# Attention: high and low parts of the negated maxima made on GpSimd, transposed by VectorE two maxima later; quantising in four pieces

### Which function is being tuned?

```python
k_eff1 = w[0] * k1 + w[1] * k2
k_eff2 = w[2] * k1 + w[3] * k2
attn = (einsum(q1, k_eff1) + einsum(q2, k_eff2)) * scale
attn = softmax(attn, axis=-1)          # exp(attn - max), over its sum
out  = einsum('bhqk,bhkd->bhqd', attn, v)
```

```python
scale = clip(mean(abs(w_latent), axis=1), 1e-05, None)
tern  = clip(round(w_latent / scale), -1.0, 1.0)
w     = tern * scale                   # in effect
```

### Which lines change?

The cast to the high part and the subtraction for the low part move from VectorE to GpSimd. VectorE transposes a group's parts after it has reduced two maxima of the next group, waiting for the low part first; the last group is transposed after the last maximum. GpSimd now copies the values of units 0 and 1 at the start, then takes, unit by unit, the two groups of maxima, in units 0 and 1 a quarter of the weight quantising after each group, then the copy of the next unit's values, and in odd units from 3 on the multiplication of finished heads. The DMA queue waits for the last quantising step instead of a copy of the values before it writes into the scratch that quantising uses.

```diff
--- before.py
+++ after.py
@@ -466,6 +466,8 @@
         self.rows = [self.wf[:, k] for k in range(FK)] + [self.wp[:, k] for k in range(DK)]
         self.f_loaded, self.p_loaded, self.small_loaded, self.mags, self.steps = (
             sem(n) for n in ("wf_loaded", "wp_loaded", "lowrank_loaded", "ffn_mags", "ffn_steps"))
+        self.counted = Count(self.steps)
+        self.quantised = 4 + 3 * (FK * D + DK * FH) // D
 
     def load(self, sp):
         fb, wf, wp, u, v, gate, wo = self.inputs
@@ -483,19 +485,21 @@
                 act.wait_ge(self.mags, r)
             nc.scalar.activation(scratch[:, 0:w.shape[-1]], w, ACT.Abs, accum_out=self.sc[:, 0, r:r + 1]).then_inc(self.mags, 1)
 
-    def quantise(self, nc, pool, above):
-
-        sc, steps = self.sc, Count(self.steps)
+    def quantise(self, nc, pool, above, quarter):
+
+        sc, steps = self.sc, self.counted
 
         def step(ins):
             steps.mark(ins)
             steps.wait(pool)
-        pool.wait_ge(self.mags, self.NR)
-        for a, b, n in ((0, FK, D), (FK, self.NR, FH)):
-            step(nc.gpsimd.tensor_scalar(sc[:, 1, a:b], sc[:, 0, a:b], 1.0 / n, 1e-5, ALU.mult, ALU.max))
-        for k, f in ((2, 0.5), (3, -0.5)):
-            step(nc.gpsimd.tensor_scalar(sc[:, k], sc[:, 1], f, None, ALU.mult))
-        for r, w in [(r, w[:, n:n + D]) for r, w in enumerate(self.rows) for n in range(0, w.shape[-1], D)]:
+        if quarter == 0:
+            pool.wait_ge(self.mags, self.NR)
+            for a, b, n in ((0, FK, D), (FK, self.NR, FH)):
+                step(nc.gpsimd.tensor_scalar(sc[:, 1, a:b], sc[:, 0, a:b], 1.0 / n, 1e-5, ALU.mult, ALU.max))
+            for k, f in ((2, 0.5), (3, -0.5)):
+                step(nc.gpsimd.tensor_scalar(sc[:, k], sc[:, 1], f, None, ALU.mult))
+        blocks = [(r, w[:, n:n + D]) for r, w in enumerate(self.rows) for n in range(0, w.shape[-1], D)]
+        for r, w in blocks[quarter * len(blocks) // 4:(quarter + 1) * len(blocks) // 4]:
             up = above[:, 0:D]
             times = (sc[:, 1, r:r + 1], ALU.mult) if r < FK else (None,)
             step(nc.gpsimd.tensor_scalar(up, w, sc[:, 2, r:r + 1], times[0], ALU.is_gt, *times[1:]))
@@ -1853,6 +1857,7 @@
     LOADS = (2 + 2 * QC) * len(PAIR_Q)
     AHEAD = HG * QH
     LEAD = 12
+    TURN = 2
     WPARTS = 2
     PART = BANK // WPARTS
 
@@ -1872,17 +1877,9 @@
                 dve.wait_ge(max_done, MAXES * u + t + 1)
                 nc.vector.tensor_reduce(mx[:, u % RING, h * QT + q:h * QT + q + 1], ps[:, b:b + 2].rearrange("p a n -> p (a n)"), AX, ALU.max, negate=True).then_inc(red_done, 1)
 
-            def negated_rows(u, qc):
-
-
-                found = mx[:, u % RING].rearrange("p (y x b q) -> p y x b q", y=2, b=QC, q=QH)[:, :, :, qc]
-                hi, lo = (nmp[:, qc, :, a].rearrange("p y (x q) -> p y x q", q=QH) for a in range(PARTS))
-                n = QC * u + qc + 1
-                dve.wait_ge(red_done, MAXES * u + AHEAD * (qc + 1))
-                nc.vector.tensor_copy(hi.bitcast(F32R), found).then_inc(nm_hi, 1)
-                dve.wait_ge(nm_hi, n)
-                nc.vector.tensor_tensor(lo.bitcast(F32R), found, hi, op=ALU.subtract).then_inc(nm_lo, 1)
-                dve.wait_ge(nm_lo, n)
+            def turn_rows(u, qc):
+
+                dve.wait_ge(nm_lo, QC * u + qc + 1)
                 if u > 0:
                     dve.wait_ge(row_loaded[(u - 1) % RING], 16 * ROWS * (QC * ((u - 1) // RING) + qc + 1))
                 nc.vector.transpose(nmT[:, qc], nmp[:, qc].rearrange("p y a m -> p (y a m)")).then_inc(nm_turned, 1)
@@ -1892,8 +1889,10 @@
                     reduce(u, t)
                     if u % 2 == 1 and u > 1 and t == 2 * LEAD:
                         invert_sums(dve, u // 2 - 1)
-                    if (t + 1) % AHEAD == 0:
-                        negated_rows(u, t // AHEAD)
+                    groups, past = divmod(MAXES * u + t + 1, AHEAD)
+                    if groups > 0 and past == TURN:
+                        turn_rows((groups - 1) // QC, (groups - 1) % QC)
+            turn_rows(UNITS - 1, QC - 1)
 
         @block.scalar
         def _(act):
@@ -1928,7 +1927,21 @@
                 nc.gpsimd.memset(KQ[RING - 1][HALF * y + 32:HALF * (y + 1), 0].rearrange("p h n -> p (h n)").bitcast(F32), 1.0).then_inc(ones_ready, 1)
             pool.wait_ge(ones_ready, 2)
             pool.wait_ge(ready, 1)
-            for u in range(UNITS):
+
+            def negated_rows(u, qc):
+
+
+                found = mx[:, u % RING].rearrange("p (y x b q) -> p y x b q", y=2, b=QC, q=QH)[:, :, :, qc]
+                hi, lo = (nmp[:, qc, :, a].rearrange("p y (x q) -> p y x q", q=QH) for a in range(PARTS))
+                n = QC * u + qc + 1
+                pool.wait_ge(red_done, MAXES * u + AHEAD * (qc + 1))
+                if u > 0:
+                    pool.wait_ge(nm_turned, QC * (u - 1) + qc + 1)
+                nc.gpsimd.tensor_copy(hi.bitcast(F32R), found).then_inc(nm_hi, 1)
+                pool.wait_ge(nm_hi, n)
+                nc.gpsimd.tensor_tensor(lo.bitcast(F32R), found, hi, op=ALU.subtract).then_inc(nm_lo, 1)
+
+            def values(u):
                 if u > 0:
                     pool.wait_ge(vo_ready, KT * u)
                 if u > 1:
@@ -1937,14 +1950,19 @@
                 for kt in range(KT):
                     nc.gpsimd.tensor_copy(VO[:, u % 2, kt, :, 0:HD],
                                           V[:, KT * (b + 1) + kt, HG * HD * g:HG * HD * (g + 1)].rearrange("p (h c) -> p h c", h=HG)).then_inc(vo_ready, 1)
-                if u == 1:
-                    ffw.quantise(nc, pool, kept)
-                if u > 3 and u % 2 == 0:
-                    pool.wait_ge(vo_ready, KT * (u + 1))
-                    weigh_heads(pool, u // 2 - 2)
-                    pool.wait_ge(weighed, PIECES * (u // 2 - 1))
-            pool.wait_ge(vo_ready, KT * UNITS)
-            weigh_heads(pool, UNITS // 2 - 2)
+            for u in range(2):
+                values(u)
+            for u in range(UNITS):
+                for qc in range(QC):
+                    negated_rows(u, qc)
+                    if u < 2:
+                        ffw.quantise(nc, pool, kept, QC * u + qc)
+                if 0 < u < UNITS - 1:
+                    values(u + 1)
+                if u > 2 and u % 2 == 1:
+                    pool.wait_ge(vo_ready, KT * min(u + 2, UNITS))
+                    weigh_heads(pool, (u - 3) // 2)
+                    pool.wait_ge(weighed, PIECES * ((u - 1) // 2))
 
         @block.sync
         def _(sp):
@@ -1985,7 +2003,7 @@
                 if u + 1 < UNITS:
                     rows(u + 1, 0)
                 if u == 2:
-                    sp.wait_ge(vo_ready, KT * 3)
+                    sp.wait_ge(ffw.steps, ffw.quantised)
                 if u > 0 and u % 2 == 0:
                     spread_inverses(sp, u // 2 - 1)
             heads(UNITS - 1)
```

### What does the profiler show before the change?

One profiled execution on the slowest core, in us unless ns is written; L12 is line 12 of the kernel. 1 busy time (PEld: TensorE's weight loads), 2 busy tenths in 40 slices (PEclk: granted clock), 3 DMA queues, 4 the chain that ended last, 5 costly groups with the idle time before them and its releaser, 6 DMA issues. The chain is left out here.

```text
span 1744.6 us, 40230 instructions
## 1 busy us (share of the span) xinstructions
PE 1527.0 (88%) x14142; PEld 1006.2 (58%) x14144; DVE 1184.2 (68%) x2319; ACT 979.9 (56%) x2029; POOL 419.2 (24%) x617
## 2 busy tenths in 40 slices
PE   5979999999999999998789975999794489999990
PEld 4843333333333333334678874888683189999980
DVE  6768999999999999941478848654558922222225
ACT  2425888888888888882154521444232055555543
POOL 3148001010110101000103325422212045555540
PEclk9966999999999999997899985999897589999995
DMA  5942223223233323010100001233208632222218
GB/s 180 292 157 38 45 45 58 45 57 61 49 69 53 61 52 64 9 21 20 14 0 1 1 14 50 78 102 94 76 0 288 196 114 71 69 72 70 69 61 289
DMA packets 122967, 135.24 MB, mean 78 GB/s; under 512 B 29301, under 2 KB 93833, under 8 KB 122697
## 3 DMA queue, kind: packets, MB, share of 16 engines
q1 hardware_dynamic: 110056, 107.60, 24.3%
q0 software_dynamic: 7584, 20.72, 3.6%
q10 hardware_dynamic: 5184, 4.98, 0.8%
HBM read 92.23 MB, written 36.04 MB: 74 GB/s over the span
## 5 line engine op out<-in xcount | busy, mean ns | idle before, releaser
L1873 DVE TENSOR_REDUCE mx<-ps 128x1 f32<-128x1024 f32 x512 | 611.2, 1218 | 23.2 <-PE ps L2004 19.0
L1916 ACT ACTIVATE PR<-ps 128x512 f32<-128x512 f32 x1024 | 557.2, 599 | 100.5 <-PE ps L2049 46.9
L2004 PE MATMUL ps<-KQ 48*128 48x512 f32 x1024 | 391.5, 465 | 10.7 <-PEq L249 6.0
L2049 PE MATMUL ps<-KQ 50*128 50x512 f32 x1024 | 380.6, 451 | 0.0
L2033 PE MATMUL ps<-PR,VO 128*32 128x256 f32 x4096 | 330.6, 395 | 9.2 <-ACT PR L1916 8.7
L2049 PEld LDWEIGHTS ps<-KQ 50*128 50x128 f32 x1024 | 156.7, 187 | 217.2 <-ACT PR L1916 200.0
L2033 PEld LDWEIGHTS ps<-PR,VO 128*32 128x32 f32 x4096 | 81.1, 108 | 196.1 <-ACT PR L1916 98.0
L2004 PEld LDWEIGHTS ps<-KQ 48*128 48x128 f32 x1024 | 160.3, 194 | 30.3 <-DVE mx L1873 24.0
L1760 PEld LDWEIGHTS ps<-e_xinT,e_w 128*128 128x128 f32 x1264 | 155.0, 194 | 5.8 <-issue 1.8
L1760 PE MATMUL ps<-e_xinT,e_w 128*128 128x128 f32 x1264 | 155.7, 277 | 1.1 <-ACT e_xinT L1692 1.1
L1750 PE MATMUL ps<-eW,e_hiddenT 128*128 x632 | 149.3, 379 | 0.0
(11 more groups left out here) (273 smaller groups left out, 2069.6 us busy)
## 6 DMA issues: line engine op xcount, KB each, us to landing
qk_parts<-parts SPq DMA_DIRECT2D x8, 2048.0 KB, 7.9
TB<-toeplitz_lines SPq DMA_DIRECT2D x32, 512.0 KB, 6.5
KQ<-qk_parts SPq DMA_DIRECT2D x96, 128.0 KB, 4.8
KQ<-qk_parts SPq DMA_DIRECT2D x192, 64.0 KB, 2.4
eW<-in_L_ffn_W SPq DMA_DIRECT2D x16, 512.0 KB, 6.8
eW<-in_L_ffn_W SPq DMA_DIRECT2D x8, 1024.0 KB, 12.3
e_got<-expert_outputs SPq DMA_DIRECT2D x16, 512.0 KB, 9.5
X<-in_L_attn_x SPq DMA_DIRECT2D x8, 512.0 KB, 4.7
```

Source lines behind the costliest of these rows:

```text
L1873: nc.vector.tensor_reduce(mx[:, u % RING, h * QT + q:h * QT + q + 1], ps[:, b:b + 2].rearrange("p a n -> p (a n)"), AX, ALU.max, negate=Tr ...
L1916: nc.scalar.activation(PR[:, kt % 2, h], ps[:, st_bank(u, s)], ACT.Exp).then_inc(exp_done, 1)
L2004: made = nc.tensor.matmul(ps[:, max_bank(u, t) + k], of_tile(queries(u % RING), h, q), kq[half(h, KROWS), 0, h % HR, k * BANK:(k + 1) * BA ...
L2049: nc.tensor.matmul(ps[:, st_bank(u, s)], kq[half(h, AROWS), 0, h % HR, kt * P:(kt + 1) * P], queries(u % RING)[half(h, AROWS), qc, h % HR] ...
```

### What were the times without the change?

| | us |
|---|---|
| median of three runs | 1747.04 |
| lowest and highest run | 1740.47, 1750.1 |
| span of the profiled execution | 1744.6 |
| TensorE matmul busy, whole span | 1527.0 (88%) |
| VectorE busy, whole span | 1184.2 (68%) |
| ScalarE busy, whole span | 979.9 (56%) |
| GpSimd busy, whole span | 419.2 (24%) |
| stretch 300 to 500 us: PE, DVE, ACT, POOL busy | 197.30, 194.08, 175.65, 14.10 of 200 |

### What happened to the run time?

Change in run time: -0.33%.

The changed kernel took 1740.41 us, the median of 20 runs (1734.78 to 1748.67), against 1747.11 us for the kernel before in 20 runs beside it. The ratio is 0.9967, 95% interval 0.9953 to 0.998. That is 5.8 us of 1747 (0.0033 x 1747), with 3.5 to 8.2 us in the interval. The profiled execution took 1745.76 us, in the upper part of the 20, so its span of 1744.0 us says nothing of the gain; the attention inside it does.

What follows compares the result with a forecast made beforehand. TensorE was taken to set the pace in the steady attention, with VectorE nearly full too. Gains of 4.6 us over some 31 groups and 0.4 us at the start summed to 5 us, giving 1742.3 us, range 1735 to 1749.

Steps and rivals of the forecast that it cites:

- Only the part beyond the slack counts: VectorE's hold once a group: of about 0.6 us small work, 0.15 us reaches TensorE; the remaining 0.45 us is slack.
- The number of groups: Steady attention: TensorE's 0.15 us wait goes in each of some 31 groups, 4.6 us in all.
- The transposition two maxima later fits: VectorE in the steady attention: the transposition left to it, about 0.2 us two maxima later, fits in the 0.45 us slack.
- Both operations: GpSimd's two small operations: about 0.25 us each, inside the two maxima's 2.4 us.
- The start: Start of attention, no second product between: VectorE paces the maxima, which gives another 0.4 us.
- GpSimd's access: Way to end slower: GpSimd's access slows VectorE; 0.5 us more a group, about 1763 us; slower had chance 0.07.
- GpSimd late with a group: GpSimd behind quantising or awaiting inverse sums, VectorE waits in order: 0.5 us more a group, about 1763 us; slower 0.07.

### Why was the prediction right, and what it missed?

The prediction was 1742.3 us, 5 us below the kernel before, and 1740.4 us were measured, a gain of 5.8 us (ratio 0.9967, interval 0.9953 to 0.998, that is 3.5 to 8.2 us).

**The main cause.** In the kernel before VectorE did a cast, a subtraction and a transposition in one go behind every 16th maximum and so freed a pair of PSUM banks late; TensorE, which sets the pace, waited 0.15 us for it. The change takes that wait away: the two matmuls that stood 0.15 us apart stand 0.01 us apart, and the group of 16 maxima takes 20.11 us instead of 20.27. Over the 29 groups from the 48th to the 512th maximum the profiles show 583.2 us against 588.4, that is 5.2 us: 4.6 from the wait (29 x 0.16) and 0.6 from the collisions told of below.

**Only the part beyond the slack counts: right.** The prediction let 0.15 us of about 0.6 us of small work on VectorE reach TensorE and called the other 0.45 us slack. Here a hold is the time from the start of the 16th reduction to the start of the next one, small work included. With the hold made 0.42 us longer by cast and subtraction done twice, TensorE's wait rose from 0.15 to 0.58 us and the group to 20.68 us. With the transposition put straight behind the 16th maximum, where VectorE must wait 0.60 us for GpSimd, the hold was 1.95 us from start to start instead of 1.82, the group 20.40 us, and the gain was lost (ratio to before 1.0019, 0.9995 to 1.0043). So giving work to another engine was worse than useless while the result was wanted at once. With all three operations left on VectorE and only set two maxima apart, the group was 20.11 us and the ratio 0.996 (0.9937 to 0.9983): the place between the reductions is the cause, and the work that went to GpSimd is not.

**The number of groups: two too many, made up for by a size.** The prediction counted some 31 groups at 0.15 us, 4.6 us. The profiles show 29 at 0.16 us, 4.6 us as well. Of the other two, the first is counted again in the prediction's separate term for the start, judged below. In the second nothing was to be gained: TensorE's granted clock was 0.50 of the full one there, a step of one maximum took 2.16 us, and the reduction behind the hold started 2.16 us after the one before it in both kernels. That both products come out the same is chance.

**The transposition two maxima later fits: right.** In the profile GpSimd's cast (198 ns) and subtraction (223 ns) are done 1.8 us before VectorE comes to the transposition, which is 0.20 us long and leaves no trace in TensorE's steps of 1.23 us. Both operations were forecast at 0.25 us.

**The start: size right, ground half wrong.** The prediction gave 0.4 us to the first 28 maxima because VectorE paces them. From the start of the writing of ones into VO to the end of the 28th maximum the profiles show 37.28 us before and 36.92 after, 0.36 us. But VectorE waits 0.17 us for TensorE in every pair there, and with all three operations left on VectorE and spread the 28 maxima took 36.91 us too: here as well the place counts and not the work, and each small piece fits into one of these waits. What is longer is paid for: with cast and subtraction twice this hold grew by 1.07 us and the 28 maxima by 1.08 us (38.36).

**What it missed.** It named GpSimd's access only as a danger of the change. It was a cost of the kernel before: there GpSimd's multiplication of heads fell three times on VectorE's small operations, stretched the subtraction from 0.17 us to 0.34 to 0.45 us and once the cast to 0.24 us, and with the slack spent all of it went to TensorE (groups of 20.42 to 20.54 us, 0.68 us in all). GpSimd's new order puts that work elsewhere. That wasn't needed for the gain: with the three operations spread on VectorE and GpSimd's old order nine of them were stretched, to 0.23 to 0.48 us, and the groups still took 20.11 us. The Trainium skill, SBUF — State Buffer, section "Who interferes with whom", says that a VectorE instruction with two inputs in SBUF contends with a GpSimd instruction that reads SBUF, and that a tensor_reduce on trn2 never does. The traces agree for these two: the stretched subtraction has two SBUF inputs and met a multiplication that reads SBUF, while the reductions, which here read PSUM, kept 1.22 us throughout. The cast, with one input in SBUF, was stretched as well, so not every stretch needs two inputs.

**GpSimd late with a group: did not come true, and was a real danger.** The strongest way to end slower was GpSimd being behind. With the quantising in one piece behind the first group VectorE stood 27.4 us at one transposition and the kernel ended 23 us above before. The four pieces are what keeps the change from that: each took 11.4 to 15.2 us and was over before the next group of 16 maxima was.

**What stays open.** With GpSimd's new order alone, all three operations at once on VectorE and groups of 20.27 us, the kernel was timed twice, at 0.9975 (0.9952 to 0.9997) and 0.9976 (0.9962 to 0.9991) of before, 4 us faster. The trace accounts for 0.6 us of it, the collisions above (587.8 us for the 29 groups against 588.4). Its attention was shorter by more, 3.4 us in the second profile, but 2.7 us of that go with TensorE's granted clock, which rose 6.4 us earlier there. No pattern ties this rise to the order: counted from the writing of ones into VO, it came after 54 and 49 us in the two profiles of the new order alone, after 60 us both in the changed kernel and with the transposition at once, and, with GpSimd's old order, after 56 us in the kernel before, 66 us with the operations spread and 46 us with cast and subtraction twice.

In the timed runs, too, part of the gain goes with the clock. Their mean granted clock was 0.9163 and 0.9178 with the new order alone, beside 0.9145 and 0.9161 for the kernel before. If a straight line of time on clock with a common slope is laid through the runs of both kernels, gains of 2.1 and 2.9 us remain (each give or take 1.9 and 1.6). The spread kernel, with GpSimd's old order, also ran at a higher clock than the kernel before beside it (0.9171 to 0.9145), so the clock is not plainly the order's doing. By such a line its gain is 3.9 us, give or take 1.6. So a gain of some 2 us of the order is neither placed nor ruled out, and the full change's 5.8 us is not split to the last microsecond between bank and order. The bank's part is what the traces show, 29 times 0.16 us, or 4.6 us.

### What carries over to other kernels?

When the engine that sets the pace is served through a small ring of buffers, look at the longest hold of the serving engine between two services, not at its busy time: here a hold of 1.65 us from start to start, 0.45 us more than a service, was free, and what three longer holds had above it was paid in full. Small side work is best cut into pieces and set between services; that gave the whole per-group gain without a second engine. If it is given to another engine, take the result some services later, and see that this engine has nothing long ahead of it in its queue.

### What did the runs show of the hardware?

**The granted clock rises at another moment in each run.** While the first maxima are made the clock is at 0.50 (1.2 GHz). It rose to 1.00 (2.4 GHz) at about 159 us in the profile of before, 164 us in the changed kernel's, 159 us and 152 us in the two of the new order alone, and 170 us in that of the spread operations. At the low level a step of one maximum takes 2.16 us, at the high one 1.23 us, so each microsecond of delay costs 0.43 us ((2.16 - 1.23) / 2.16). The spread kernel:

```profile
169.13 1.23 DVE L1873 TENSOR_REDUCE mx<-ps 128x1 f32<-128x1024 f32 x1 [0.94 <-PE ps L2011]
170.76 5.01 DVE L1873 TENSOR_REDUCE mx<-ps 128x1 f32<-128x1024 f32 x4 [0.40 <-PE ps L2011]
```

In these five profiles the first part of the attention took 66.8 to 73.8 us, and at this price the moments of the rise account for its differences to within 0.2 us. That is more than the change is worth, so single spans can't judge it. The Trainium skill, TensorE: Matmul & The Clock Gate, section What's actually happening, says that a gate passes half or all of the clock's pulses by how busy TensorE has lately been; the two levels seen here agree with it. What released the clock the traces don't show: in the kernel before TensorE was counted as busy for all of the 5 us from 150 to 155, at the low level, as it was behind the rise.

**Behind one long hold the granted clock fell.** In the kernel with cast and subtraction twice, one multiplication of heads fell on all four small operations (0.38 to 0.39 us each, lines below, VectorE). The reductions stood 3.07 us apart, and between 360 and 365 us the granted clock fell to 0.50, where it stayed till about 382 us; the group, from the start of its predecessor's 16th reduction to that of its own, took 30.33 us instead of 20.68.

```profile
355.16 1.23 DVE L1873 TENSOR_REDUCE mx<-ps 128x1 f32<-128x1024 f32 x1 [0.34 <-PE ps L2005]
356.42 0.39 DVE L1883 CAST nmp<-mx 128x16 fp32r<-128x16 f32 x1
...
358.23 4.58 DVE L1873 TENSOR_REDUCE mx<-ps 128x1 f32<-128x1024 f32 x4
...
385.50 1.23 DVE L1873 TENSOR_REDUCE mx<-ps 128x1 f32<-128x1024 f32 x1 [0.34 <-PE ps L2005]
```

```profile
355.00:360.00 5.00, 4.09 (x38) 1.55 (x36) 4.66 (x8) 3.75 (x7) 3.36 (x8) 1.00 0.28 48
360.00:365.00 5.00, 5.00 (x35) 1.83 (x36) 4.03 (x4) 2.77 (x5) 0.00 (x0) 0.63 0.99 152
365.00:370.00 5.00, 5.00 (x28) 1.43 (x27) 2.45 (x2) 2.49 (x5) 0.00 (x0) 0.50 0.42 55
```

TensorE's busy time just before the fall is the lowest of the stretch, 4.09 of 5 us. It was seen once. Neither the hold nor the heavy DMA share behind it (0.99) is shown to be the cause: later in the same profile a hold of 2.90 us, from 530.65 us on, had TensorE busy for 4.25 of 5 us and a DMA share of 1.03 just behind, and the clock stayed at 1.00.
